# A state-space and feed-forward kernel: the hardware loop over its periods replaced by straight code

### What does this kernel compute?

```python
# attention part: a selective scan, x is 2 x 4096 x 256
xz = x @ W_in + b_in; xh, z = split(xz)
xh = silu(causal_conv(xh, conv_w) + conv_b)          # 4 taps, 512 channels
Bmat = (xh @ W_x + b_x)[..., d_state:]               # 16 states
delta = softplus(xh @ W_dt + b_dt)
h = exp(delta * A) * h + delta * Bmat * xh           # step by step along 4096
y = (h.sum(-1) + xh * D) * silu(z)
x = layernorm(x + y @ W_out + b_out)
# feed-forward part, hidden width 1024
g = silu(x @ w1.T * w1_s) * (x @ w2.T * w2_s)
g = gelu(g @ h1.T * h1_s)
g = gelu(g @ h2.T * h2_s)
x = layernorm(x + g @ w3.T * w3_s)
```

### Which lines change?

The periods 3 to 14 are written out too, on every engine, so the period number is a Python integer everywhere and every semaphore count is a constant. The increments of the semaphores `sp_passed`, `pool_passed`, `pe_passed`, `dve_passed` and `act_passed`, which nobody waits for and which stood between waits, are gone. The tables, the tiles, the banks and the arithmetic stay.

```diff
-LOOP = (OVER + 1, LAST + 1 + FIRST)
...
-def for_periods(eng, period, begin=FIRST):
-    for p in range(begin, LOOP[0]):
-        period(p)
-    with eng.Fori(LOOP[0], LOOP[1]) as p:
-        period(p)
-    for p in range(LOOP[1], LAST + OVER + 1):
+def for_periods(period, begin=FIRST):
+    for p in range(begin, LAST + OVER + 1):
         period(p)
...
-        sp_passed = sem("sp_passed")
-        pool_passed = sem("pool_passed")
-        pe_passed = sem("pe_passed")
-        dve_passed = sem("dve_passed")
-        act_passed = sem("act_passed")
...
                 pool.wait_ge(scanned, STEPS * Q * n + Q * i + Q)
-                pool.sem_inc(pool_passed, 1)
                 nc.gpsimd.tensor_copy(state[:, b, g, q * Q:(q + 1) * Q], h[:, i % HS, :, T - 1]).then_inc(saved, 1)
...
                     pe.wait_ge(xT_loaded, 16 * (2 * e + b) + 16)
-                    pe.sem_inc(pe_passed, 1)
                     dst = claim(e, key)
...
-            for_periods(pool, period)
+            for_periods(period)
...
-                    for_periods(pe, period, 1)
+                    for_periods(period, 1)
```

More of the change, by code:

```diff
@@ L499, in period @@
                                 wait_full(sp, e1, key)
-                                sp.sem_inc(sp_passed, 1)
                             load_xT(e, b)
@@ L566, in period @@
                                 load_chunk(c)
-            for_periods(sp, period)
+            for_periods(period)
             sp.wait_ge(o_stored, 32 * (LAST + 1))
@@ L695, in make_a @@
                 act.wait_ge(a_ready, 1)
-                act.sem_inc(act_passed, 1)
             act.wait_ge(consts_ready, 1)
@@ L941, in period @@
                 use_exp()
-            for_periods(act, period)
+            for_periods(period)
         @block.tensor
@@ L1255, in residual @@
                 dve.wait_ge(norm_link, TB * n + TB)
-                dve.sem_inc(dve_passed, 1)
                 for c in range(TB):
@@ L1372, in period @@
                         make_flag()
-            for_periods(dve, period)
+            for_periods(period)
             dve.wait_ge(rs_ready2, LAST + 1)
```

### Where does the old version spend its time?

One profiled execution on the slowest core, in us unless ns is written; L12 is line 12 of the kernel. 1 busy time (PEld: TensorE's weight loads), 2 busy tenths in 40 slices (PEclk: granted clock), 3 DMA queues, 4 the chain that ended last, 5 costly groups with the idle time before them and its releaser, 6 DMA issues.

```text
span 2643.6 us, 48924 instructions
## 1 busy us (share of the span) xinstructions
PE 2482.4 (94%) x13442; PEld 2093.5 (79%) x13442; DVE 2207.8 (84%) x3743; ACT 2185.7 (83%) x4108; POOL 1993.7 (75%) x2184
## 2 busy tenths in 40 slices
PE   5678999999999999999999999999999999999987
PEld 4557888888888888888888888888888888887776
DVE  7999888897979879798897979889797988989631
ACT  4768889898988979888898988989898997989643
POOL 4777778777877877888787788878787887788632
PEclk7779999999999999999999999999999999999999
DMA  6542332333333333334233333334334333333332
GB/s 236 168 152 78 135 116 97 120 127 103 117 134 109 112 106 121 118 116 133 89 132 102 125 122 114 116 100 136 98 120 134 117 102 116 120 110 108 104 120 97
DMA packets 105502, 315.81 MB, mean 119 GB/s; under 512 B 11520, under 2 KB 28800, under 8 KB 104704
## 3 DMA queue, kind: packets, MB, share of 16 engines
q1 hardware_dynamic: 105152, 311.84, 35.0%
HBM read 294.49 MB, written 20.45 MB: 119 GB/s over the span
## 4 chain that ended last, share of the span: by engine, by line
PE 44%; DVE 22%; issue 15%; ACT 13%; POOL 5%; DVEq 1%; ACTq 0%; DMA 0%; POOLq 0%; SPq 0%
PE bank L1061 27%; DVE h L1331 12%; PE ysum L1097 7%; ACT decay L874 4%; POOL drive L638 3%; PE bank L1048 3%; PE bank L1025 2%; PE bank L1000 2%; DVE raw_a L1278 2%; PE bank L974 2%; ACT L704 2%; DVE bank L1211 2%; PE bank L1077 1%; DVE bank L1240 1%; DVE u L1211 1%
## 5 line engine op out<-in xcount | busy, mean ns | idle before, releaser
L1331 DVE TENSOR_TENSOR_SCAN h<-decay,state,drive 128x256 f32<-128x256 f32 x2048 | 1379.2, 732 | 196.7 <-ACT decay L874 138.0
L638 POOL TENSOR_TENSOR drive<-b_all,du 128x512 f32<-128x512 f32 x1024 | 1305.7, 1286 | 271.1 <-DVE h L1331 269.9
L874 ACT ACTIVATE decay<-delta,a_neg 128x256 f32<-128x256 f32 x2048 | 876.3, 467 | 162.2 <-DVE h L1331 158.2
L1097 PE MATMUL ysum<-ident,h 128*128 128x128 f32 x4096 | 536.7, 278 | 63.6 <-DVE h L1331 56.4
L1097 PEld LDWEIGHTS ysum<-ident,h 128*128 128x128 f32 x4096 | 479.1, 143 | 127.0 <-DVE h L1331 70.3
L1061 PE MATMUL bank<-b_hi,ring 128*128 128x512 f32 x1024 | 414.0, 404 | 22.7 <-DVE raw_a L1285 11.8
L1061 PE MATMUL bank<-a_hi,ring 128*128 128x512 f32 x1024 | 407.3, 398 | 10.7 <-DVE u L1211 9.8
L598 POOL TENSOR_TENSOR a_lo<-raw_a,a_hi 128x1024 fp32r<-128x1024 f32 x127 | 302.6, 2384 | 151.1 <-ACT a_hi L846 130.4
L1061 PE MATMUL bank<-b_lo,ring 128*128 128x512 f32 x1024 | 402.6, 393 | 0.0
L1061 PE MATMUL bank<-a_lo,ring 128*128 128x512 f32 x1024 | 400.1, 391 | 0.0
L1048 PE MATMUL bank<-fx,ring 128*128 128x512 f32 x1024 | 285.5, 414 | 16.0 <-DVEq L1268 6.2
(11 more groups left out here) (104 smaller groups left out, 3336.1 us busy)
## 6 DMA issues: line engine op xcount, KB each, us to landing
ring<-w_scratch SPq DMA_DIRECT2D x320, 512.0 KB, 3.3
b_all<-b_scratch SPq DMA_DIRECT2D x128, 512.0 KB, 4.3
ring<-w_scratch SPq DMA_DIRECT2D x64, 256.0 KB, 2.7
stage<-in_w_ffn SPq DMA_DIRECT2D x20, 512.0 KB, 5.8
w_scratch<-in_w_ffn SPq DMA_DIRECT2D x20, 512.0 KB, 4.2
xT<-in_x_t SPq DMA_DIRECT2D x32, 256.0 KB, 2.8
x_tok<-in_x SPq DMA_DIRECT2D x32, 256.0 KB, 3.7
xr_old<-xr_new SPq DMA_DIRECT2D x16, 512.0 KB, 4.3
```

The lines of the kernel that those rows point to most:

```text
L638: nc.gpsimd.tensor_tensor(drive[:, j % PAIRS], b_all[:, st:st + 2, :], du[:, g:g + 1, :].broadcast_to([P, 2, T]), ALU.mult).then_inc(drive ...
L874: nc.scalar.activation(decay[decay_slot(t)][:, k], delta[:, g, :], ACT.Exp, scale=a_neg[:, g, st:st + 1]).then_inc(decay_done, 1)
L1097: mm = nc.tensor.matmul(ysum[:, g % 2, c, :], h[:, i % HS, k, c * P:(c + 1) * P], ident[:], start=(i % 8 == 0 and k == 0 and c == 0), stop ...
L1331: nc.vector.tensor_tensor_scan(h[:, i % HS, 2 * second + k, :], decay[decay_slot(t)][:, k], drive[:, j % PAIRS, k, :], state[:, b, g, st:s ...
```

### What were the times without the change?

| what | value |
|---|---|
| time, median of 3 runs | 2644.07 us (2640.64 to 2645.09) |
| profiled execution: time, span | 2645.53 us, 2643.6 us |
| instructions in the span | 48924 |
| TensorE matmul (PE) busy | 2482.4 us, 94% of the span |
| TensorE weight load (PEld) busy | 2093.5 us, 79% |
| VectorE (DVE) busy | 2207.8 us, 84% |
| ScalarE (ACT) busy | 2185.7 us, 83% |
| GpSimd (POOL) busy | 1993.7 us, 75% |
| granted TensorE clock | 0.976 of full speed |
| chain that ended last, by engine | PE 44%, DVE 22%, issue 15%, ACT 13%, POOL 5% |

### What did the forecast say?

TensorE was taken as the bound, at 154.55 us a written-out period. Twelve periods saving 0.29 to 1.89 us each give 3.5 to 22.7 us; taking 1.1 us each, 13 us in all, gave 2631 us, range 2614 to 2643 us.

### Faster or slower?

Faster: a run takes 0.68% less time than it did.

The kernel after takes 2624.54 us in the median of 4 runs (2623.80 to 2625.09), against 2642.36 us before, measured beside it (2639.59 to 2645.09). The ratio is 0.9932 with an interval from 0.9915 to 0.9950, so 17.8 us are gone. The prediction was 2631 us, in a range from 2614 to 2643 us. The granted TensorE clock is the same in both profiled executions, 0.976 before and 0.977 after, so the clock is not what changed.

A forecast was written before the change was run, and what follows sets the result against it.

The forecast's parts named there:

- the periods already written out tell what the others will take: Comparing written-out and loop periods in the trace prices the change: 154.55 us written out, 156.44 us across a loop edge.
- the loop adds two costs, its turn and the waits on registers: In the loop, the turn and waits with register counts are added; a 4.09 us piece of issue shows at VectorE's edge.
- each period saves 1.1 us, 13 us in all: Over the 12 loop periods, the saving chosen between 0.29 and 1.89 us a period, or 3.5 to 22.7 us.
- the lower end of the saving: Loop periods: mean of two periods, 154.84 us, less the written-out 154.55 us, gives 0.29 us a period.
- TensorE makes part of the edge's loss good later in the period: After a loop period's edge, slack on TensorE recovers part of the loss; the two-period mean is 154.84 us against 156.44 us.
- more code need not mean more fetching: Instruction queues: writing the loop out need not raise fetching, as they already brought 3.97 MB for 48924 instructions.
- the loop's body is fetched anew in every turn: Instruction queues in the loop: over 80 bytes per executed instruction seemed to show refetching of the body each turn.
- The way to the other side: Straight programs on five engines fetch less evenly, stalling each period 1 us above the loop: about 2656 us; slower, chance 0.05.

### Why was the prediction right, and which term was off?

**The main cause of the 17.8 us is the jump back at the end of each of the loop's passes: behind it the engines, VectorE above all, began late.** The loop kept, with all its register counts and increments, but with the jump announced ahead on all engines, took 2620.86 us, against 2641.68 us for the kernel before beside it. With the announcement on VectorE alone it took 2628.16 us, against 2646.49 us on the same chip. In the trace VectorE's gap behind a jump was 4.33 us in the mean; the longest at the same place is 0.81 us in the straight code, and 1.1 us in the loop with the announcement on all engines. What an engine waits for there the profile does not name; that it is the code at the target was supposed and was not shown. Two things were measured beside it. With the jump announced on TensorE alone the instruction queue q8 brings 36 packets instead of 135, so the announcement changes what this queue brings. And where an announced jump was not taken, behind the last pass, TensorE stood still for 1.69 us with its input ready (1.39 us with the announcement on TensorE alone), which it did in no kernel that left its jump unannounced.

**That the periods already written out tell what the others will take: right.** The prediction priced the loop by a written-out period of 154.55 us. After the change the 12 periods last 154.50 us in the mean, and TensorE stands still for only 2.5 us in one of them.

**That the loop adds two costs, its turn and the waits on registers: half right.** The turn was the whole of it. A kernel with two periods in the loop's body keeps the register counts and has 5 jumps instead of 11. Its periods without a jump last 153.98 to 154.02 us, those with one 155.42 to 156.24 us. Register counts alone are thus no slower here than constants, and the 7721 instructions fewer on the page are not what the time came from. The gaps of 0.21 us that the chain of the loop shows between VectorE's steps of 0.18 us are no loss either: the sum, 0.39 us a step, is what a step takes in written-out periods (1.56 us for four).

**That each period saves 1.1 us, 13 us in all: the mechanism right, the size too small.** The kernel before needed 1873.72 / 12 = 156.14 us a period, so the saving is 1.64 us a period, 19.7 us over 12 (17.8 us in the medians). The term that was too small is the lower end of the saving, 0.29 us from a mean of two periods, which drew the middle value down. Those two periods hold the entry into the loop, which cost nothing that shows (154.60 us for the period with it, 154.57 us in straight code with the increments), and only one jump, at which TensorE fell 1.6 us behind the straight code, about the least of the 11 (the most is 4.6 us). The measured sum has two parts that work against each other. Eleven jumps cost (156.34 - 154.00) = 2.34 us each, 25.7 us, against the 154.00 us of a period in the loop whose jumps are all announced. The straight code gives back 154.50 - 154.00 = 0.50 us in each of 12 periods, 6.0 us. The difference is 19.7 us.

**That TensorE makes part of the edge's loss good later in the period: wrong, though it seemed so.** With the starts of TensorE's transposes laid side by side, the kernel before does gain 0.95 us on the kernel after in nearly every loop period, 35 to 49 us behind the edge, and gives 0.5 us of it back later. But the loop with the jumps announced on all engines has nothing to make good, and gains and gives back the same at the same places. Against that loop the kernel before gains nothing anywhere: it loses its 1.6 to 4.6 us at a turn and keeps the loss. So the small mean of two periods was not TensorE's slack. It was one cheap jump, less the 0.5 us by which the loop's code is faster in each of the two periods.

**That more code need not mean more fetching: right.** The instruction queues brought less after the change, 2.68 MB in 216 packets against 3.97 MB in 350. Fewer instructions account for a part: 7721 at the 65 bytes per instruction of the kernel after are an estimated 0.50 MB. The rest, 0.79 MB, went together with the 11 jumps; with two periods in the body and 5 jumps, 3.45 MB for 48720 instructions leave 0.28 MB by the same sum. The reason given, that the loop's body is fetched anew in every turn, was an estimate from over 80 bytes per instruction. No run shows it: the straight code has 65 bytes per instruction, and the loop with the jumps announced on all engines 28. Where the stall stands was measured: VectorE's gap of 4.33 us is at the jump, and straight code (0.81 us) and announced jumps (1.1 us) have none of that length there.

**The way to the other side, that straight code on five engines would stall more: it did not happen.** No TensorE gap was left at the edges, and the periods of the straight code last between 154.43 and 154.77 us.

### What carries over to other kernels?

Before pricing a loop, look for the same work in the trace in written-out form, and compare whole periods over many turns at one fixed mark. Two periods with one jump between them showed 0.29 us a period, where 12 showed 1.64 us. A gain later in the period is not recovery until a form without the loss has been seen not to have it. Look at the turns of a loop for gaps: VectorE stood still there for 4.33 us in the mean in this kernel, and its late start was the costly one, because TensorE, busy for 94% of the span, had to wait for it (1.73 us of gaps around a turn). Writing the loop out removed these gaps here (2624.54 us); announcing the jump on all engines did as well with the loop kept (2620.86 us), while announcing it on one engine alone gave 2628.16 us on VectorE and 2668.28 us on TensorE, and has to be measured.

### What did the runs show of the hardware that was not expected?

- The time at a jump is not that of its instructions. The periods with a jump last 156.34 us in the mean, 2.34 us longer than the 154.00 us of a loop whose jumps are all announced and which executes 60 instructions more. VectorE's gap at a jump, 4.33 us, is 3.5 us longer than the longest at the same place in straight code, 0.81 us.
- Announcing the jump on TensorE alone made the kernel slower: 2668.28 us against 2646.49 us. VectorE's gap behind a jump grew from 4.33 to 5.36 us with it. On all engines it made the kernel faster. Why is open.
- With the jump announced on all engines the instruction queues show 130 packets and 1.36 MB for 48984 instructions, 28 bytes each, against 81 before. With the announcement on TensorE alone queue q8 brings 36 packets instead of 135, with it on VectorE alone queue q14 brings 205 instead of 215. Whether less is fetched then, or part of it is not counted in these queues, was not settled.
- Periods with register counts and no stall last 154.00 us, those with constant counts 154.5 us, in kernels whose compute work is the same. It is a gain of 0.95 us 35 to 49 us behind the edge, of which 0.5 us is lost again later. Part of it can be seen: in the straight code TensorE waits there for the tile `a_lo` in every one of the 12 periods, mostly 0.52 to 0.55 us. It does so too in the last period written out ahead of the loop in the kernel before (0.53 us), and in no period with register counts. This line is the kernel after's, 44 us behind the edge:

```profile
824.29 0.39 PE L1049 MATMUL bank<-ring,a_hi 128*128 128x256 f32 x1 [0.52 <-POOL a_lo L582]
```

Why the counts change the order of events there was not isolated; the increments are not it, since putting them back left 154.57 us.
